# Post-norm attention and channel-mix layer: block 1's return moved ahead of tile 4's leaving, and kv products issued three tiles at a time

## The chip, the cores and the metric

The kernel runs on the 8 cores of one Trainium2 chip. Each core works alone on 2 of the 16 sequences (2048 tokens of 512 values). The time of a run is that of the slowest core, in microseconds (us) on the device.

## The reference, cut to what matters

```python
x = L0_attn_x                                       # (16, 1024, 512)
x = layernorm(x + attn(x))                          # first layer, its result is y
x = layernorm(x + channel_mix(x))                   # second layer

def attn(x):                                        # 16 heads of 32
    q, k, v = split(x @ Wqkv.T + bqkv)
    q, k = rope(rmsnorm(q, gq)), rope(rmsnorm(k, gk))
    qf, kf = relu(q), relu(k)
    vk  = einsum('bhlp,bhld->bhpd', [v, 1], kf)     # summed over the whole sequence: the kv products
    res = einsum('bhpd,bhld->bhlp', vk, qf)
    return rmsnorm((res[..., :-1] / (res[..., -1:] + eps)) @ Wout.T + bout, gout)

def channel_mix(x):                                 # x_prev: the token before
    xr, xk = mu_r*x + (1-mu_r)*x_prev, mu_k*x + (1-mu_k)*x_prev
    return sigmoid(xr @ W_r.T) * (relu(xk @ W_k.T)**2 @ W_v.T)
```

## The kernel before, in words

A core's 2048 tokens are 16 **tiles** of 128 tokens; 8 tiles are a sequence (TB = 8), two tiles are a **block** (BT = 2). Each float32 product is made of three reduced ones (high by high, high by low, low by high), so a product over four chunks of 128 is 12 matmuls. Four compute engines and the SP queue each walk through the same list of **slots** s, in an order written out per engine, and meet only at semaphores.

Slots 0 to 15 make q, k and v of tile s on TensorE (PE: `k_product`, `q_product`, `v_product`). ScalarE (ACT) takes v out of PSUM (`v_take`, three buffers of `v_ext`) and makes the key features (`k_features`, two buffers of `k_feat`, counted by `a_kf`); DVE and GpSimd (POOL) do the rotations in between. `kv_product(t)` adds tile t's key features times v into `psum_kv`: 16 small matmuls of 32 columns, one for each head, written as 32 in the trace. `kv_pair(s)` issues two tiles of them in every even slot; in slot 15 (LAST) tiles 14 and 15 come singly.

Nine slots later (ATTN_LAG) tile n = s - 9 passes the attention output: `q_transposes`, ACT `q_high`, DVE `q_low`, PE `o_product`, ahead of which ACT writes the bias (`o_bias`, counted by `a_po`). Tile s - 12 (Y_LAG) has its y ready: DVE `y_transpose` turns it inside 32 by 32 squares, SP `y_leave` writes it to DRAM (`y_mid`, 4 DMAs), and SP `y_return` reads it back (4 DMAs) with features on partitions, into `yT`, one of two buffers by block.

Slots 16 to 31 (from MIX_START = 16) do the channel mix of block b in slots 16 + 2b and 17 + 2b. The inputs of block b + 1 are mixed ahead of their use: ACT `before_part` reads `yT` after waiting on `y_back`, DVE `mixed` finishes them, `mixed_high` and `mixed_low` split them; then PE does `key_product(b + 1)`. In slot 17 the order on ACT is `q_high(8)`, four `before_part(1, ...)`, `o_bias(8)`; on PE it is `q_transposes(8)`, `value_product(0)`, `receptance_product(1)`, `o_product(8)`, `value_product(1)`; on DVE it is `o_norm(7)`, `q_low(8)`, `q_denominator(9)`, `mixed(1, ...)`, `h_stats`, `q_scale`, `mixed_low`, `y_transpose(5)` and the rest.

SP issues all loads and stores in one order. In slot 16 that is: the value weights after `t_kv` has counted 16 tiles, the residual load `x_res` of tile 7, `y_leave(4)` after DVE's `y_transpose(4)` (`d_yb`), then `y_return(2)` and `y_return(3)`, which are block 1. `y_return` of block 1 itself waits for its tiles to have left (`y_out`), for the last key rotation (`p_kr`, as `yT` lies over its buffers) and for POOL's `token_before(0)` (`p_c`).

The tiles of the first half and those of the mix lie over one another in one SBUF area (`area`), whose size is the larger of two sums: 9,656 words for the first half and 10,248 for the mix.

Of the kernel before, what the change touches and what calls it, by code (L numbers as in the profile page):

```python
# [31 lines left out]
P = 128  # L32
# [19 lines left out]
def postnorm_layer(nc, x, x_T, w_kqv, b_kqv, g_kq, w_out, b_out, g_out, w_ffn, mu_rk,  # L52
# [57 lines left out]
    with ctx:  # L110
# [17 lines left out]
        fold_lo = sb("fold_lo", [P, KC, D], F32R)  # L128


        qkv_words = 2 * KC * P + KC * BT + 5 * D + 7 * D + 3 * HEADS * EW + TB * 3 * HF + D
        mix_words = 2 * KC * (BLK + 1) + 3 * KC * BLK + 4 * PAIRS * BLK + 6 * D
        area = sb("area", [P, max(qkv_words, mix_words)])

# [5 lines left out]

        k_cos, k_sin = cut([P, D]), cut([P, D])
        bias_kqv = cut([P, 3, D])
        k_rot, k_feat = cut([P, D]), cut([P, 2, D])
        q_cos, q_sin = cut([P, D]), cut([P, D])
        gain_kq = cut([P, 2, D])
        cos_t = cut([P, TB, HF])
# [122 lines left out]
        def within(n, count):  # L269
            return n if 0 <= n < count else None  # L270
# [19 lines left out]
        @block.sync  # L290
        def _(sp):
            def load_x(s):
                if s >= 2:
                    sp.wait_ge(d_x, s - 1)
                sp.dma_start(xT_in[:, s % 2], x_T[s]).then_inc(x_loaded[s % 2], 16)

            def load_w(w, chunks=range(KC)):
                for c in chunks:
                    sp.dma_start(w_stage[w][c], w_kqv[c * P:(c + 1) * P, w * D:(w + 1) * D]) \
                        .then_inc(w_in[w][c], 16)  # L300

            def load_bias(w):
                sp.dma_start(bias_kqv[:, w], b_kqv[:, w]).then_inc(bias_in[w], 16)

            def load_gain(w):
                sp.dma_start(gain_kq[:, w], g_kq[:, w]).then_inc(gain_in[w], 16)

            def mix_weights(which, c):
                return w_ffn[(which * KC + c) * P:(which * KC + c + 1) * P, :]

            def y_leave(t):

                sp.wait_ge(d_yb, t + 1)
                for j in range(GROUPS):
                    sp.dma_start(y_mid[t, :, j], y_blocks[:, j]).then_inc(y_out, 16)

            def store_z(t):
                sp.wait_ge(a_zo, t + 1)
                sp.dma_start(out[t * P:(t + 1) * P, :], z_out[:, t % 2, :]).then_inc(stored[t % 2], 16)

            def y_return(t):

                b, i = divmod(t, BT)
                sp.wait_ge(y_out, 16 * GROUPS * (t + 1))
                if b == 0:
                    sp.wait_ge(d_x, TILES)
                elif b == 1:
                    sp.wait_ge(p_kr, TILES)
                need(sp, d_m, 2 * KC * (b - 1))
                need(sp, p_c, b)  # L330
                for g in range(GROUPS):
                    first = 1 + i * P + g * SQ_SIDE
                    sp.dma_start(yT[:, b % 2, :, first:first + SQ_SIDE],
                                 y_mid[t, g].rearrange("j f (c t) -> (j f) c t", t=SQ_SIDE)).then_inc(y_back[b % 2], 16)

            sp.dma_start(bias_row, b_kqv[0:1, WK]).then_inc(row_in, 16)
            load_x(0)
            load_w(WK)
            load_x(1)
            load_w(WQ, [0])  # L340
            load_bias(WQ)
            load_w(WQ, [1, 2, 3])
            load_w(WV)
            load_bias(WV)
            load_gain(WK)
            sp.dma_start(cos_t[:, :, :], rope_cos).then_inc(const_in, 16)
            sp.dma_start(sin_t[:, :, :], rope_sin).then_inc(const_in, 16)
            load_x(2)
            load_bias(WK)
            load_gain(WQ)  # L350
            sp.dma_start(ident[:, :], identity).then_inc(out_in, 16)
            sp.dma_start(bias_o[:, :], b_out).then_inc(out_in, 16)
            sp.dma_start(gain_o[:, :], g_out).then_inc(out_in, 16)
            sp.dma_start(mu[:, :, :], mu_rk).then_inc(out_in, 16)

            for s in range(SLOTS):
                if 0 < s and s + 2 < TILES:
                    load_x(s + 2)
                if s == 1:
                    sp.wait_ge(d_w[WK], KC)  # L360
                    for c in range(KC):
                        sp.dma_start(key_stage[c], mix_weights(1, c)).then_inc(key_in, 16)
                if s == 2:
                    for c in range(KC):
                        sp.dma_start(wo[:, c], w_out[c * P:(c + 1) * P, :]).then_inc(wo_in, 16)
                if s == MIX_START:

                    sp.wait_ge(t_kv, TILES)
                    for c in range(KC):
                        sp.dma_start(val_stage[c], mix_weights(2, c)).then_inc(val_in, 16)  # L370
                n = attn_tile(s)
                if n is not None:
                    need(sp, p_h, n - 1)
                    sp.dma_start(x_res[:, n % 2, :], x[n * P:(n + 1) * P, :]).then_inc(res_loaded[n % 2], 16)
                if s == MIX_START - 1:
                    for t in range(BT):
                        y_return(t)
                if s == TILES - 1:
                    sp.wait_ge(d_qs, REC_AFTER)
                    for c in range(KC):  # L380
                        sp.dma_start(rec_stage[c], mix_weights(0, c)).then_inc(rec_in, 16)
                if within(s - Y_LAG, TILES) is not None:
                    y_leave(s - Y_LAG)
                if s == MIX_START:
                    for t in range(BT):
                        y_return(BT + t)
                if s == MIX_START + 1:
                    y_return(2 * BT)
                t = within(s - MIX_START - 1, TILES)
                if s > MIX_START and within(s - Y_LAG, TILES) is not None:  # L390

                    y_return(s - Y_LAG)
                if t is not None and t < LAST:
                    store_z(t)
            sp.wait_ge(d_zo, 1)
            sp.dma_start(out[LAST * P:, HALVES[1]], z_out[:, LAST % 2, HALVES[1]]).then_inc(stored[LAST % 2], 16)
            sp.wait_ge(stored[0], 16 * (TILES // 2))
            sp.wait_ge(stored[1], 16 * (TILES // 2 + 1))

        @block.tensor  # L400
        def _(pe):
# [37 lines left out]
            def kv_product(s):  # L439

                seq, t = divmod(s, TB)
                pe.wait_ge(a_kf, s + 1)
                pe.wait_ge(a_v, s + 1)
                if t == 0:
                    need(pe, a_kd, seq)
                for c in range(KC):
                    for g in range(HC):
                        h = c * HC + g
                        last = nc.tensor.matmul(
                            kv_cols[g * DH:(g + 1) * DH, c, :], k_feat[:, s % 2, h * DH:(h + 1) * DH],  # L450
                            v_ext[:, s % 3, h, :], start=(t == 0 and c == 0), stop=(t == TB - 1),
                            skip_group_check=True, tile_position=(0, g * DH))
                last.then_inc(t_kv, 1)

            def kv_pair(s):

                if s % 2 == 0:
                    kv_product(s - 2)
                    kv_product(s - 1)

            def fold_transposes(seq):

# [106 lines left out]
            for s in range(2, MIX_START):  # L569
                n = attn_tile(s)  # L570
                k_product(s)
                if s < TB + 1:
                    q_product(s)
                    kv_pair(s)
                    v_product(s)
                elif s == TB + 1:

                    fold_transposes(0)
                    sums_broadcast(0)
                    q_product(s)  # L580
                    fold_product(0)
                    q_transposes(n)
                    v_product(s)
                    o_product(n)
                elif s < LAST:
                    q_product(s)
                    q_transposes(n)
                    kv_pair(s)
                    v_product(s)
                    o_product(n)  # L590
                else:

                    q_transposes(n)
                    kv_product(s - 1)
                    v_product(s)
                    q_product(s)
                    kv_product(s)
                    o_product(n)
            for s in range(MIX_START, SLOTS - 1):
# [32 lines left out]
        def _(act):  # L632
# [78 lines left out]
            def k_features(s):  # L711
# [3 lines left out]
                    act.wait_ge(p_rms, s + 1)  # L715
                else:
                    act.wait_ge(p_kl, 1)
                need(act, t_kv, s - 1)
                nc.scalar.activation(k_feat[:, s % 2], k_rot[:, :], ACT.Relu, scale=rms[:, s, SK:SK + 1]).then_inc(a_kf, 1)

            def take_kv(seq):

# [807 lines left out]
```

## Time and profile before

| what | value |
|---|---|
| three timed runs | 382.59, 363.33, 382.08 us; median 382.08 |
| the profiled execution's own time | 363.33 us |
| its span on the slowest core (core 0) | 361.5 us; the other seven 359.4 to 361.2 |
| busy, share of the span | PE 95%, PE weight loads 79%, DVE 75%, ACT 63%, POOL 48% |
| mean granted TensorE clock, core 0 | 0.981 |
| DMA | 30.84 MB, mean 85 GB/s |

The profile shows one execution, that of 363.33 us, on its slowest core; 1.8 us of that time lie outside the span. Times in the rows are us from the start of the span unless marked ns. PE's matmuls are pipelined: the distance between the starts of two is what one costs, not its printed length. The idle time ahead of an instruction stands in brackets with the engine that ended it.

### The profile page before, as it was taken

Reading aid. Unit: us, or ns where it says so; the run is one execution under the profiler, and the core shown is the slowest. Engines: PE = TensorE matmul, PEld = TensorE weight load, DVE = VectorE, ACT = ScalarE, POOL = GpSimd, SP = SyncE. Lnnn points to the kernel's source line nnn. Section 1 sums busy time; section 2 is a strip of 40 time slices with the busy share of each in tenths; the row PEclk is TensorE's granted clock in tenths of the full one; section 3 lists DMA queues with packets and bytes.
Section 4 is the critical chain, followed back from the end, with each engine's and each line's share of the span. In section 5 each row is a group of like instructions: output and inputs, shape, how many; then the busy total and the mean of one; then the engine's idle time right before and its main releaser. Section 6 shows DMA issues by size and latency. Waiting matters only on the chain.

```text
span 361.5 us, 6463 instructions; the slowest of 8 cores (359.4 to 361.5 us)
## 1 busy us (share of the span) xinstructions
PE 342.8 (95%) x2167; PEld 285.2 (79%) x2167; DVE 271.5 (75%) x472; ACT 228.2 (63%) x463; POOL 172.9 (48%) x279
## 2 busy tenths in 40 slices
PE   7999999999999999999999099999999999999993
PEld 5787888887688888887697079898898888988983
DVE  3768666555998987896699288899999967583835
ACT  4866656557665655655884157666876677584942
POOL 2027754444347556766662035448565465424231
PEclk9999999999999999999999869999999999999997
DMA  6996011102111121144400514143333432334011
GB/s 176 320 298 195 31 32 30 31 29 60 58 27 36 58 87 42 47 85 151 148 1 15 101 45 102 39 110 89 88 83 92 115 91 55 96 95 106 32 44 72
DMA packets 54947, 30.84 MB, mean 85 GB/s; under 512 B 35585, under 2 KB 44417, under 8 KB 54914
## 3 DMA queue, kind: packets, MB, share of 16 engines
q1 hardware_dynamic: 54770, 30.29, 31.3%
q8 instruction: 17, 0.28, 0.3%
q14 instruction: 16, 0.13, 0.1%
q10 hardware_dynamic: 144, 0.13, 0.1%
HBM read 22.03 MB, written 8.39 MB: 84 GB/s over the span
## 4 chain that ended last, share of the span: by engine, by line
PE 75%; issue 9%; DVE 5%; POOL 4%; ACT 3%; DMA 2%; SPq 1%; POOLq 0%; DVEq 0%; ACTq 0%
PE psum_q L417 7%; PE psum_q L414 7%; PE psum_q L416 7%; PE psum_k L416 6%; PE psum_k L414 6%; PE psum_k L417 6%; PE psum_v L414 5%; PE psum_v L416 5%; PE psum_v L417 5%; PE psum_o L414 4%; PE psum_o L416 4%; PE psum_o L417 4%; PE psum_t L501 2%; PE psum_kv L414 2%; PE psum_kv L417 2%
## 5 line engine op out<-in xcount | busy, mean ns | idle before, releaser
L1302 POOL TENSOR_TENSOR area<-area 128x256 f32<-128x256 f32 x32 | 24.1, 776 | 48.2 <-DVE area L1011 48.2
L1359 POOL TENSOR_SCALAR var_eps<-mean_var 128x1 f32<-128x1 f32 x31 | 9.6, 309 | 63.4 <-DVE mean_var L1079 62.4
L414 PE MATMUL psum_v<-wa_hi,area_r 128*128 128x512 f32 (+1 forms) x92 | 36.8, 400 | 0.0
L414 PE MATMUL psum_q<-wa_hi,key_hi 128*128 128x256 f32 x128 | 36.5, 285 | 0.0
L770 ACT ACTIVATE area<-area,mu_rest 128x256 f32<-128x256 f32 x56 | 24.2, 499 | 19.1 <-DMA area<-y_mid 19.1
L417 PE MATMUL psum_q<-wa_hi,key_lo 128*128 128x256 f32 x128 | 36.2, 283 | 0.0
L416 PE MATMUL psum_q<-wa_lo,key_hi 128*128 128x256 f32 x128 | 36.2, 283 | 0.0
L416 PE MATMUL psum_v<-wa_lo,area_r 128*128 128x512 f32 (+1 forms) x92 | 35.7, 388 | 0.0
L414 PE MATMUL psum_o<-fold_hi,qT_hi 128*128 128x512 f32 x64 | 26.6, 415 | 9.5 <-ACT psum_o L653 9.5
L417 PE MATMUL psum_v<-wa_hi,area_r 128*128 128x512 f32 (+1 forms) x92 | 35.5, 385 | 0.0
L1109 DVE SCALAR_TENSOR_TENSOR area<-area,mu 128x256 f32<-128x256 f32 x64 | 26.4, 473 | 10.5 <-ACT area L770 10.5
L1396 POOL TENSOR_TENSOR wa_lo<-area,wa_hi 128x512 fp32r<-128x512 f32 x16 | 22.5, 1426 | 20.0 <-ACT wa_hi L782 20.0
L1302 POOL TENSOR_TENSOR q_ring<-area 128x256 f32<-128x256 f32 x32 | 24.1, 773 | 13.3 <-DVE area L1011 13.3
L1354 POOL TENSOR_TENSOR h_sum<-h_sum,x_res 128x512 f32<-128x512 f32 x16 | 23.4, 1461 | 11.3 <-DVE h_sum L1072 11.3
L414 PE MATMUL psum_k<-wa_hi,area_r 128*128 128x512 f32 x64 | 25.2, 393 | 1.2 <-DVE wa_lo L981 1.2
L416 PE MATMUL psum_o<-fold_lo,qT_hi 128*128 128x512 f32 x64 | 25.9, 405 | 0.0
L417 PE MATMUL psum_o<-fold_hi,qT_lo 128*128 128x512 f32 x64 | 25.9, 404 | 0.0
L414 PE MATMUL psum_q<-wa_hi,area_r 128*128 128x512 f32 x64 | 25.3, 395 | 0.0
L416 PE MATMUL psum_k<-wa_lo,wa_hi 128*128 128x512 f32 x64 | 25.0, 390 | 0.0
L414 PE MATMUL psum_k<-wa_hi 128*128 128x512 f32 x64 | 24.9, 390 | 0.0
L417 PE MATMUL psum_q<-wa_hi,area_r 128*128 128x512 f32 x64 | 24.9, 390 | 0.0
L416 PE MATMUL psum_k<-wa_lo,area_r 128*128 128x512 f32 x64 | 24.9, 389 | 0.0
(188 smaller groups left out, 1033.4 us busy)
## 6 DMA issues: line engine op xcount, KB each, us to landing
area<-x_T SPq DMA_DIRECT2D x16, 256.0 KB, 2.8
x_res<-x SPq DMA_DIRECT2D x16, 256.0 KB, 3.3
y_mid<-y_blocks SPq DMA_DIRECT2D x64, 64.0 KB
area<-y_mid SPq DMA_DIRECT2D x64, 64.0 KB, 2.8
out<-area SPq DMA_DIRECT2D x15, 256.0 KB, 2.6
y<-w_kqv SPq DMA_DIRECT2D x8, 256.0 KB, 6.7
y<-w_ffn SPq DMA_DIRECT2D x6, 256.0 KB, 8.7
q_ring<-w_kqv SPq DMA_DIRECT2D x4, 256.0 KB, 8.5
```

Of the source, the lines that this page charges most:

```text
L414: nc.tensor.matmul(psum, lhs_hi(c), rhs_hi(c), start=(c == 0 and not onto), stop=False, skip_group_check=onto)
L416: nc.tensor.matmul(psum, lhs_hi(c), rhs_lo(c), start=False, stop=False, skip_group_check=onto)
L417: last = nc.tensor.matmul(psum, lhs_lo(c), rhs_hi(c), start=False, stop=(c == KC - 1), skip_group_check=onto)
L501: last = nc.tensor.transpose(chunks(psum_t)[:, c], q_scaled[:, n % 2, c * P:(c + 1) * P], ident[:, :])
L770: nc.scalar.activation((mix_k, mix_r)[i // KC][:, c], yT[:, b % 2, c, 0:BLK], ACT.Copy, scale=mu_rest[:, 1 - i // KC, c:c + 1]).then_inc(a ...
L1109: nc.vector.scalar_tensor_tensor(out=mix, in0=y_part, scalar=mu[:, 1 - i // KC, c:c + 1], in1=rest, op0=ALU.mult, op1=ALU.add).then_inc(d_ ...
L1302: last = nc.gpsimd.tensor_tensor(parts[0][:, :, side], parts[1][:, :, side], parts[2][:, :, 1 - side], ALU.add)
L1354: nc.gpsimd.tensor_tensor(h_sum[:, n % 2, :], h_sum[:, n % 2, :], x_res[:, n % 2, :], ALU.add) \
L1359: nc.gpsimd.tensor_scalar(var_eps[:, place, n:n + 1], mean_var[:, place, n, 1:2], LN_EPS, None, ALU.add).then_inc(eps_added, 1)
L1396: nc.gpsimd.tensor_tensor(xr_lo[:, c], mix_r[:, c], f32(xr_hi[:, c]), ALU.subtract).then_inc(p_ml, 1)
```

## The change

Three things, which touch SP, PE and ACT. On SP, `y_return(2)` and `y_return(3)` stand ahead of `y_leave(4)` in slot 16. On PE, `kv_group` issues tiles 0 to 2, 3 to 5 and 6 to 7 of a sequence in its slots 3, 6 and 8 (slots 11 and 14 in the second sequence); tiles 14 and 15 come together after slot 15's `q_product`, instead of tile 14 ahead of `v_product`. `k_feat` gets a third buffer, with which `k_features` waits for one kv product less; the first half's sum of words becomes 10,168.

```diff
-        qkv_words = 2 * KC * P + KC * BT + 5 * D + 7 * D + 3 * HEADS * EW + TB * 3 * HF + D
+        qkv_words = 2 * KC * P + KC * BT + 5 * D + 8 * D + 3 * HEADS * EW + TB * 3 * HF + D
...
-        k_rot, k_feat = cut([P, D]), cut([P, 2, D])
+        k_rot, k_feat = cut([P, D]), cut([P, 3, D])
...
+                if s == MIX_START:
+
+                    for t in range(BT):
+                        y_return(BT + t)
                 if within(s - Y_LAG, TILES) is not None:
                     y_leave(s - Y_LAG)
-                if s == MIX_START:
-                    for t in range(BT):
-                        y_return(BT + t)
...
-                            kv_cols[g * DH:(g + 1) * DH, c, :], k_feat[:, s % 2, h * DH:(h + 1) * DH],
+                            kv_cols[g * DH:(g + 1) * DH, c, :], k_feat[:, s % 3, h * DH:(h + 1) * DH],
...
-            def kv_pair(s):
-
-                if s % 2 == 0:
-                    kv_product(s - 2)
-                    kv_product(s - 1)
+            def kv_group(s):
+
+                done = (s - 1) % TB + 1
+                if done in (3, 6, 8):
+                    for t in range(s - (2 if done == 8 else 3), s):
+                        kv_product(t)
...
-                    kv_pair(s)
+                    kv_group(s)
...
                     q_transposes(n)
-                    kv_product(s - 1)
                     v_product(s)
                     q_product(s)
+                    kv_product(s - 1)
                     kv_product(s)
                     o_product(n)
...
-                need(act, t_kv, s - 1)
-                nc.scalar.activation(k_feat[:, s % 2], k_rot[:, :], ACT.Relu, scale=rms[:, s, SK:SK + 1]).then_inc(a_kf, 1)
+                need(act, t_kv, s - 2)
+                nc.scalar.activation(k_feat[:, s % 3], k_rot[:, :], ACT.Relu, scale=rms[:, s, SK:SK + 1]).then_inc(a_kf, 1)
```

## Rows read from the trace of the kernel before

**Rows 1.** PE in order of time around slot 17: start, length, operation, idle before.
```profile
198.45 0.39 PE L416 MATMUL psum_k<-wa_lo,wa_hi 128*128 128x512 f32 x1
198.68 0.39 PE L417 MATMUL psum_k<-wa_hi,wa_lo 128*128 128x512 f32 x1
208.52 0.77 PE L414 MATMUL psum_o<-fold_hi,qT_hi 128*128 128x512 f32 x1 [9.45 <-ACT psum_o L653]
...
216.88 0.60 PE L501 MATMUL psum_t<-ident,q_scaled 128*128 128x128 f32 x4
```

**Rows 2.** The chain of work that ended last, 184 to 217 us: start, length, what.
```profile
195.20 0.63 DVE y_blocks L1089
```

**Rows 3.** ACT in order of time, slot 17.
```profile
193.45 0.59 ACT L756 ACTIVATE qT_hi<-psum_t 128x512 fp32r<-128x512 f32 x1
206.19 1.71 ACT L770 ACTIVATE area<-area,mu_rest 128x256 f32<-128x256 f32 x4 [12.15 <-DMA area<-y_mid]
```

**Rows 4.** The SP queue in order of time: DMAs issued in slot 16.
```profile
172.36 1.76 SPq L370 DMA_DIRECT2D area<-w_ffn  x4
...
198.16 5.27 SPq L333 DMA_DIRECT2D area<-y_mid  x8
```

**Rows 5.** POOL in order of time: the memset of token_before(0), behind the last key rotation.
```profile
172.11 0.10 POOL L1378 MEMSET area<- 128x4 f32 x1
```

**Rows 6.** Stretches of core 0: busy time by engine, then the granted clock (1.00 is full).
```profile
208.50:216.90 8.40, 8.38 (x25) 6.64 (x26) 7.50 (x15) 4.42 (x10) 3.48 (x8) 0.64 0.21 48
216.90:308.00 91.10, 91.10 (x517) 79.89 (x516) 81.57 (x149) 64.69 (x126) 51.87 (x81) 1.00 0.36 88
```

**Rows 7.** DVE in order of time, slots 17 to 22.
```profile
199.34 0.25 DVE L1053 RECIPROCAL den<-den 128x16 f32<-128x16 f32 x1
206.73 1.68 DVE L1109 SCALAR_TENSOR_TENSOR area<-area,mu 128x256 f32<-128x256 f32 x4 [7.13 <-ACT area L770]
...
210.95 0.70 DVE L1089 STREAM_TRANSPOSE y_blocks<-y 128x512 f32<-128x512 f32 x1
...
215.65 0.75 DVE L1072 SCALAR_TENSOR_TENSOR h_sum<-psum_o,rms,gain_o 128x512 f32<-128x512 f32 x1 [0.29 <-POOL rms L1348]
...
241.66 0.73 DVE L1072 SCALAR_TENSOR_TENSOR h_sum<-psum_o,rms,gain_o 128x512 f32<-128x512 f32 x1
```

**Rows 8.** The same DVE instruction one pair of slots on (tile 12).
```profile
264.32 0.73 DVE L1072 SCALAR_TENSOR_TENSOR h_sum<-psum_o,rms,gain_o 128x512 f32<-128x512 f32 x1
```

**Rows 9.** PE at the head of slot 20, and that slot's o_product.
```profile
239.88 0.60 PE L501 MATMUL psum_t<-ident,q_scaled 128*128 128x128 f32 x4
...
246.07 0.40 PE L414 MATMUL psum_o<-fold_hi,qT_hi 128*128 128x512 f32 x1
```

**Rows 10.** All 16 of one DVE line: shortest, median and longest in ns.
```profile
L1041 DVE SCALAR_TENSOR_TENSOR q_prod<-q_ring,k_sum x16: 646/682/1607, 92.5 to 276.5; 128x512 f32<-128x512 f32 x16
```

**Rows 11.** DVE: the second mixed_low of block 7.
```profile
337.69 0.69 DVE L1116 TENSOR_TENSOR wa_lo<-area,wa_hi 128x512 fp32r<-128x512 f32 x1 [0.53 <-ACT wa_hi L782]
```

**Rows 12.** PE: the first matmul of key_product(7).
```profile
339.01 0.28 PE L414 MATMUL psum_q<-wa_hi,key_hi 128*128 128x256 f32 x1
```

**Rows 13.** PE around the kv products of slot 2 (first two rows) and slot 4.
```profile
30.63 0.39 PE L417 MATMUL psum_q<-wa_hi,area_r 128*128 128x512 f32 x1
...
32.32 0.50 PE L414 MATMUL psum_v<-wa_hi,area_r 128*128 128x512 f32 x1
...
48.53 0.39 PE L417 MATMUL psum_q<-wa_hi,area_r 128*128 128x512 f32 x1
48.85 0.77 PE L449 MATMUL psum_kv<-area 128*32 128x33 f32 x64
49.55 0.50 PE L414 MATMUL psum_v<-wa_hi,area_r 128*128 128x512 f32 x1
49.88 0.39 PE L416 MATMUL psum_v<-wa_lo,area_r 128*128 128x512 f32 x1
```

**Rows 14.** ACT: the key features of tile 3, for slot 4's pair.
```profile
45.21 0.71 ACT L719 ACTIVATE area<-area,rms 128x512 f32<-128x512 f32 x1
```

More of the change, by code:

```diff
@@ L381, in _ @@
                         sp.dma_start(rec_stage[c], mix_weights(0, c)).then_inc(rec_in, 16)
-                if within(s - Y_LAG, TILES) is not None:
-                    y_leave(s - Y_LAG)
                 if s == MIX_START:
@@ L386, in _ @@
                         y_return(BT + t)
+                if within(s - Y_LAG, TILES) is not None:
+                    y_leave(s - Y_LAG)
                 if s == MIX_START + 1:
@@ L587, in _ @@
                     q_transposes(n)
-                    kv_pair(s)
+                    kv_group(s)
                     v_product(s)
```

## The prediction

> **What bounds the kernel now.** I read the busy shares first, then the chain of waits, then each engine in order of time around the places that the diff touches. The chain lies on PE for nearly all of slots 2 to 14 and 18 to 29, so there only PE's own work counts. It leaves PE at two places, from slot 15 into 17 and in the last 15 us. The reader is to see the pause in slot 17: PE ends `receptance_product(1)` one matmul of 0.23 after 198.68, at 198.9, and `o_product(8)` starts at 208.52, released by ACT's `o_bias(8)`; 9.6 us of nothing [rows 1]. ACT was free from 194.0 and stood 12.15 us in front of block 1's first `before_part`, for the DMA into `yT` [rows 3]. SP had issued that DMA only after `y_leave(4)`, whose tile DVE turned at 195.20 [rows 2], though it reads tiles 2 and 3; its eight issues run from 198.16 without a gap [rows 4]. So block 1 waited behind tile 4 for no data of tile 4. All eight cores show this pause.
>
> The granted clock after it is 0.64, and it is 1.00 again from 216.9 on [rows 6]: part of that stretch ran at 1.2 GHz, after PE had stood idle. From 208.52 to 216.88 PE does 24 matmuls [rows 1], which at 0.23 each are 5.5 us; they took 8.36, so 2.8 us went there.
>
> **The sum's base.** The trace is of the execution of 363.33 us (span 361.5 and 1.8 around it). The median of the three runs is 382.08, which no trace here accounts for; my forecast is for an execution like the profiled one. About 2%, 7 us, is what a measurement of this kernel tells from no change.
>
> **The returns moved ahead.** Removed from the path: the wait for tile 4. SP is free in slot 16 after the value weights, issued from 172.36 for 1.76 us [rows 4], and one `x_res` load that I take at one such issue: about 174.7. The other conditions hold by then or soon: `p_kr` and `p_c` by POOL's memset at 172.11, which follows the last key rotation in POOL's order [rows 5]; tile 3 left in slot 15, ahead of the weights in the same queue. From turning tile 4 to ACT's start, a leaving, eight returns and both landings took 206.19 - 195.83 = 10.4 us [rows 2, 3]. Even if tile 3 needed all of this after 172.4, and then the eight issues of 5.3 us and a landing within 3 us followed, block 1 would be there at 191; by the likelier reckoning at 174.7 + 5.3 + 3 = 183. ACT asks at 194.0. The cover is 3 to 11 us. The eight DMAs (64 KB each) now land near the value weights, not beside tile 4; `y_leave(4)` still waits for 195.8 and is not held up; tile 8's `x_res`, behind them in the queue, goes out 5 us earlier.
>
> What is late next in slot 17: ACT does four `before_part` (1.7 us [rows 3]) to 195.8, then `o_bias(8)`, which wants DVE's `o_norm(7)`; that and `q_low(8)` stand right behind the turning that ended at 195.8 [rows 2], about 0.65 us each, so both are done by 197.1. PE arrives at 198.9: no wait. **Gain 9.6**, and with no idle time ahead there is no reason in the rows for the lower clock: **2.8** more (bounds 0 and 2.8). PE's slot 18 begins at 216.88 - 12.4 = 204.5.
>
> DVE cannot follow that far. It lost 7.13 us in the pause, not 12.4; its `mixed(1)` now starts at 199.6, behind `q_denominator(9)`, and from there to `o_norm(8)` of slot 18 it needs the same 8.9 us [rows 7]: 208.5, so 4.0 behind PE's slot, where before it was 1.2 ahead (215.65 against 216.88). The pair of slots 18 and 19 took DVE 26.0 us with its waits [rows 7], the next pair 22.66 with hardly one [rows 7, 8]; PE needs 239.88 - 216.88 = 23.0 [rows 1, 9]. I take 23.5 for the first pair, near the steady one, as the waits were on PE, which is now ahead, plus 0.9 for one long `q_prod` [rows 10]. Slot 20 then starts at 227.5 on PE and at 232.0 on DVE; `q_low(11)` ends some 2 us later, 234.0, while PE comes to `o_product(11)` 6.19 us into the slot [rows 9], at 233.7. That is a wait of 0.3 (bounds 0 and 2.8, if the pair takes 26.0). Afterwards DVE wins 0.34 per pair, but stays 4.2 behind where it was 1.78 [rows 7, 9]: 2.4 later to slot 24. The y it turns late leaves and returns late, tile after tile on SP, and reaches block 7, whose second `mixed_low` ended at 338.38 [rows 11] and is wanted six matmuls of 0.12 after 339.01, at 339.73 [rows 12]: 1.35 to spare, so about 1.1 of wait. **Given back 1.4** (bounds 0 and 4).
>
> A row on DVE's pace: `q_prod` takes 646 ns at its shortest and 1607 at its longest [rows 10], and the long ones start beside a large POOL operation. The Trainium skill (SBUF — State Buffer, Who interferes with whom) states a lock there: a DVE instruction with two SBUF inputs and a GpSimd one that reads SBUF exclude each other, and the second is blocked for the whole of the first. By that rule DVE's pair would grow with each new meeting, not by a share; the trace agrees as far as 0.96 us of extra length goes. What it would do here is the first rival.
>
> **The kv groups.** Slot 2 is special: from the last q matmul to the first v matmul 1.69 us pass [rows 13] instead of 0.23, as PE waits for the features of tile 1. The first v matmul itself costs 0.1 more than 0.23, so 1.57. Slot 4's pair costs 49.55 - 48.53 - 0.23 and 0.1, 0.89, of which 0.70 are the two products [rows 13]. A third tile adds 0.35, so a group of three costs 1.24. First sequence: 1.57 + 3 x 0.89 = 4.24 becomes 2 x 1.24 + 0.89 = 3.37. Second, up to slot 14: 3 x 0.89 becomes 2 x 1.24, taken at slot 4's price. In all **1.1** (bounds 0, if a wait at tile 2's features takes slot 2's place, and 1.6). The merged pair of slot 15 saves another 0.3 on PE, but there the chain runs from `k_product(15)` through DVE, POOL and ACT, so I count nothing. Does a group find its features? Its last tile is s - 1, as in a pair: slot 4's were made by 45.92 [rows 14] for a start at 48.85, 2.9 us to spare. The third buffer lets `k_features` wait for less and covers the longer life of a tile's features; `v_ext` has three already. The SBUF area doesn't grow, as the mix needs more words than 10,168.
>
> **Sum:** 9.6 + 2.8 + 1.1 - 1.4 = 12.1; 363.33 - 12.1 = **351.2**.
>
> **Rivals.**
> *DVE becomes the bound.* For it: it starts 4 us behind, and 22.66 of 23.0 leaves it little. Against: the steady pairs do fit. If pairs take 24.5 (23.5 and one more long meeting), PE follows by 1.5 in each of three pairs: 4.5 given back beside the 1.4, so 355.7; at 26.0 it is 9.0, and 360.2. The lock named above is this rival's mechanism.
>
> *The returns are not early.* If tile 3's landing, or something that shares the queue with the value weights, holds them until after tile 4, only the groups are left: 362.2. Against it stand the 3 to 11 us of cover; for it only that I see no row of tile 3's landing.
>
> *Slower: the pause comes again at each later block.* Block 2 needs tile 5, turned on DVE 4.22 + 0.63 us after 199.6 [rows 7], at 204.5; the same loop of 10.4 ends at 214.9, and ACT asks at about 216, half a pair after 204.5. If the loop is later than that by x, PE pauses x and restarts slowly (2.8) at blocks 2, 3 and 4: 3 (x + 2.8) exceeds the 13.5 won from x = 1.7 on, and x = 4 gives 370. Against: PE would have to outrun the loop by more at each block, while one pause gives DVE and SP the time back.
>
> **How the numbers follow.** Forecast 0.74 (351.2; by itself 348.5 to 354, with each bound on its own); DVE as the bound 0.13; returns not early 0.06; slower 0.03; 0.04 for better than 348.5, where waits vanish and the groups save their most. The range 348 to 356.5 takes in the forecast and most of the first rival, about 0.85. Faster by over 2% means below 356.1: 0.74 + 0.04 + 0.09 of the first rival = 0.87. Within 2%: the rest of it and the second rival, 0.10. Slower: 0.03.
>
> **What would show it.** On SP: eight returns issued at about 175, ahead of the four leavings at 195.8. On ACT: no wait at `before_part(1)`. On PE: no gap over 1 us in slot 17 and a granted clock of 1.00 between 195 and 215; slot 18 beginning 12 to 14 us earlier. Small PE waits for DVE (`q_low`) near slot 20 and for `mixed_low` in the last four slots, about 1.4 together. kv groups of about 1.05 in slots 3, 6, 11 and 14, no wait in slot 2. A gap in slot 17 that stays, or PE waits for DVE of more than 4 us, would prove me wrong.

## The result, and the profile after

The changed kernel takes 353.07, 352.05, 353.13 and 352.36 us beside 363.33 and 363.05 us for the kernel before on the same chip: a ratio of 0.971 (95% interval 0.968 to 0.974), faster by 10.5 us between the medians. Runs in which a die ran at a lower clock (382.59 and 382.08 before, 372.21 after) are left out here; the median of 382.08 that stood over the prediction was one of them. Against the profiled execution before, 363.33, the forecast change was -12.1 and the measured one 353.07 - 363.33 = -10.3.

The profiled execution after is the one of 353.07, span 351.3. Its cores end at different times, which matters below (the view of cores, cut):

```profile
core 1: 351.3 us, clock 0.995
...
core 3: 348.0 us, clock 1.000
core 4: 351.3 us, clock 0.998
```

All rows below are of core 1, the slowest, unless another is named. First SP in slot 16, in order of time (start, length, line, operation, how many):

```profile
171.23 1.75 SPq L370 DMA_DIRECT2D area<-w_ffn  x4
...
173.57 6.62 SPq L333 DMA_DIRECT2D area<-y_mid  x8
195.06 2.31 SPq L315 DMA_DIRECT2D y_mid<-y_blocks  x4
```

The eight returns of block 1 go out at 173.57, 21.5 us ahead of tile 4's leaving; before they followed it, at 198.16 [rows 4]. The leaving is not held up. ACT, in slot 17:

```profile
193.13 1.70 ACT L772 ACTIVATE area<-area,mu_rest 128x256 f32<-128x256 f32 x4
195.69 0.60 ACT L655 ACTIVATE psum_o<-bias_o 128x512 f32<-128x512 f32 x1 [0.86 <-DVE h_sum L1074]
```

No bracket stands behind block 1's first `before_part`: the wait of 12.15 [rows 3] is gone. ACT waits 0.86 for DVE's `o_norm(7)` ahead of `o_bias(8)` instead, the next condition in line, and is done at 196.3, before PE comes. PE, at the end of `receptance_product(1)`, at `o_product(8)` and at the head of slot 18:

```profile
197.86 0.39 PE L418 MATMUL psum_k<-wa_hi,wa_lo 128*128 128x512 f32 x1
198.08 0.39 PE L415 MATMUL psum_o<-fold_hi,qT_hi 128*128 128x512 f32 x1
...
203.53 0.60 PE L503 MATMUL psum_t<-ident,q_scaled 128*128 128x128 f32 x4
```

From 197.86 to 198.08 is the ordinary 0.22 of one matmul, where 9.6 us of nothing lay [rows 1]. The slot's 24 matmuls take 203.53 - 198.08 = 5.45 instead of 8.36, and slot 18 begins 216.88 - 203.53 = 13.35 earlier. The windows (busy time and count of PE, weight load, DVE, ACT, POOL; then the granted clock, the DMA share and GB/s) show full clock throughout:

```profile
195.00:215.00 20.00, 20.00 (x115) 17.54 (x114) 19.62 (x36) 11.96 (x24) 10.57 (x15) 1.00 0.40 89
...
309.00:335.00 26.00, 23.91 (x148) 21.08 (x148) 17.49 (x33) 17.68 (x36) 8.82 (x12) 1.00 0.26 64
```

In the first row PE has no idle time, where before the clock stood at 0.64 [rows 6]. In the second, near the end, 2.1 of 26 us are idle. So the gain is complete by slot 18 and some of it is given back at the end. PE at the head of slot 24, at the `key_product`s of blocks 6 and 7 and at the first matmul behind block 7's; then, of the kernel before (core 0), the head of slot 24 and the same last matmul:

```profile
272.53 0.60 PE L503 MATMUL psum_t<-ident,q_scaled 128*128 128x128 f32 x4
...
309.36 0.36 PE L415 MATMUL psum_q<-wa_hi,key_hi 128*128 128x256 f32 x1 [0.20 <-DVE wa_lo L1118]
...
328.20 0.36 PE L415 MATMUL psum_q<-wa_hi,key_hi 128*128 128x256 f32 x1 [1.51 <-DVE wa_lo L1118]
...
329.34 0.39 PE L415 MATMUL psum_q<-wa_hi,key_hi 128*128 128x256 f32 x1 [0.19 <-DVE wa_lo L1118]
...
334.48 0.40 PE L415 MATMUL psum_k<-wa_hi 128*128 128x512 f32 x1
```

```profile
285.88 0.60 PE L501 MATMUL psum_t<-ident,q_scaled 128*128 128x128 f32 x4
...
344.77 0.40 PE L414 MATMUL psum_k<-wa_hi 128*128 128x512 f32 x1
```

Slot 24 begins at 272.53, 13.35 earlier than before (285.88), so nothing was lost from slot 18 to there. Before, `key_product(7)` began at 339.01 [rows 12], 53.13 behind the head of slot 24; here 328.20 - 272.53 = 55.67. On all eight cores it was 53.13 before; after, it is 55.19, 55.67, 53.91, 53.13, 55.68, 55.52, 53.86 and 53.13 for cores 0 to 7. Cores 3 and 7, which lose nothing at that matmul, have the spans of 348.0; cores 1 and 4, which lose most, have 351.3. What is lost is one thing, in the last four slots, and it differs by core.

DVE's `o_norm` of tiles 8 and 14, six slots apart; that of tile 14 before; and POOL's and DVE's rows of slot 19:

```profile
207.15 0.73 DVE L1074 SCALAR_TENSOR_TENSOR h_sum<-psum_o,rms,gain_o 128x512 f32<-128x512 f32 x1
...
275.86 0.73 DVE L1074 SCALAR_TENSOR_TENSOR h_sum<-psum_o,rms,gain_o 128x512 f32<-128x512 f32 x1
```

```profile
286.98 0.73 DVE L1072 SCALAR_TENSOR_TENSOR h_sum<-psum_o,rms,gain_o 128x512 f32<-128x512 f32 x1
```

```profile
218.63 1.30 POOL L1356 TENSOR_TENSOR h_sum<-h_sum,x_res 128x512 f32<-128x512 f32 x1
```

```profile
219.06 1.41 DVE L1043 SCALAR_TENSOR_TENSOR q_prod<-q_ring,k_sum 128x512 f32<-128x512 f32 x1
```

Three pairs of slots take DVE 275.86 - 207.15 = 68.71, 22.90 each, and PE 272.53 - 203.53 = 69.00, 23.00 each. DVE's `o_norm` starts 3.62 behind the head of slot 18 on PE (before 1.23 ahead of it) and 3.33 behind that of slot 24 (before 1.10); this distance is called its lag below. `q_prod` takes 1.41 in each odd slot, where it meets POOL's residual sum, and 0.68 in each even one. The Trainium skill (SBUF — State Buffer, Who interferes with whom) describes this as an exclusive lock on a port pair that DVE and GpSimd share; the rows agree in kind, an addition of 0.73 per meeting, and the pairs still fit into PE's.

The chain that ended last, by engine, is where the page shows the new order of things:

```profile
PE 41%; DVE 24%; DMA 10%; issue 9%; SPq 8%; ACT 3%; POOL 3%; DVEq 0%; POOLq 0%; ACTq 0%
```

Followed back from the end it runs through PE to the wait at 329.34, then through SP and its DMAs to 287, then through DVE to slot 17. PE, on the chain before for nearly all of that way, has no idle time from 195 to 309; the chain names DVE only because the tile that DVE turned late is what PE waited for at the very end. SP's part of it, and ACT's first `before_part` of block 7; then the first leaving and that `before_part` in the kernel before, on core 0:

```profile
287.69 2.33 SPq L315 DMA_DIRECT2D y_mid<-y_blocks  x4
292.64 2.54 SPq L333 DMA_DIRECT2D area<-y_mid  x4
295.22 0.60 SPq L319 DMA_DIRECT2D out<-area  x1
295.87 2.34 SPq L315 DMA_DIRECT2D y_mid<-y_blocks  x4
301.45 2.52 SPq L333 DMA_DIRECT2D area<-y_mid  x4
...
319.80 2.53 SPq L333 DMA_DIRECT2D area<-y_mid  x4
```

```profile
325.09 1.72 ACT L772 ACTIVATE area<-area,mu_rest 128x256 f32<-128x256 f32 x4 [4.68 <-DMA area<-y_mid]
```

```profile
298.60 2.27 SPq L315 DMA_DIRECT2D y_mid<-y_blocks  x4
```

```profile
334.20 1.71 ACT L770 ACTIVATE area<-area,mu_rest 128x256 f32<-128x256 f32 x4 [3.54 <-DMA area<-y_mid]
```

This is a series in SP's own order, four times over: leaving issued (2.3), its landing (292.64 - 290.02 = 2.6 for tile 12, 3.1 to 3.3 for the later ones), return issued (2.5; 3.4 for tile 14), store issued (0.6), next leaving. On core 3 the landings are 2.6 to 2.9. From the first leaving's issue to block 7's first `before_part` core 1 takes 325.09 - 287.69 = 37.4 and core 3 34.6; before, core 0 took 334.20 - 298.60 = 35.6. Over the eight cores it is 34.6 to 37.7 here and was 34.6 to 36.3 before. A long series does not belong to a core: core 1, which takes 37.4 here, took 34.7 before.

kv: PE in slot 3, and the one new small wait, in slot 10:

```profile
38.71 0.39 PE L418 MATMUL psum_q<-wa_hi,area_r 128*128 128x512 f32 x1
39.03 1.07 PE L450 MATMUL psum_kv<-area 128*32 128x33 f32 x96
40.03 0.50 PE L415 MATMUL psum_v<-wa_hi,area_r 128*128 128x512 f32 x1
...
111.02 0.50 PE L415 MATMUL psum_o<-fold_hi,qT_hi 128*128 128x512 f32 x1 [0.29 <-DVE qT_lo L1068]
```

A group of three costs 40.03 - 38.71 - 0.23 = 1.09, and 0.1 at the first v matmul, 1.19; a pair cost 0.89 [rows 13]. There is no stop in slot 2 any more.

### The profile page after: what moved, and what is told of

It reads as the page before. It is cut to its first block, busy times and chain, and to the rows that moved or that the text cites. A ratio compares the mean times of both kernels' runs of the same rounds, so it can differ in the third digit from the quotient of the medians.

```text
span 351.3 us, 6463 instructions; the slowest of 8 cores (348.0 to 351.3 us)
## 1 busy us (share of the span) xinstructions
PE 340.1 (97%) x2167; PEld 282.9 (81%) x2167; DVE 272.2 (77%) x472; ACT 226.9 (65%) x463; POOL 174.0 (50%) x279
## 4 chain that ended last, share of the span: by engine, by line
PE 41%; DVE 24%; DMA 10%; issue 9%; SPq 8%; ACT 3%; POOL 3%; DVEq 0%; POOLq 0%; ACTq 0%
DMA y_mid<-y_blocks 6%; PE psum_q L415 4%; PE psum_q L418 4%; PE psum_q L417 4%; SPq L333 4%; PE psum_k L415 4%; PE psum_k L418 4%; PE psum_k L417 4%; PE psum_v L415 3%; DVE area L1111 3%; PE psum_v L418 3%; PE psum_v L417 3%; DVE stats L1079 3%; SPq L315 3%; DVE q_prod L1043 2%
## 5 line engine op out<-in xcount | busy, mean ns | idle before, releaser
L1361 POOL TENSOR_SCALAR var_eps<-mean_var 128x1 f32<-128x1 f32 x31 | 11.4, 368 | 63.3 <-DVE mean_var L1081 62.5
L784 ACT ACTIVATE wa_hi<-area 128x512 fp32r<-128x512 f32 x32 | 19.4, 623 | 15.4 <-DVE area L1111 15.4
L415 PEld LDWEIGHTS psum_q<-wa_hi,key_hi 128*128 128x128 f32 x128 | 24.5, 191 | 3.4 <-issue 2.5
L415 PE MATMUL psum_o<-fold_hi,qT_hi 128*128 128x512 f32 x64 | 25.6, 400 | 0.3 <-DVE qT_lo L1068 0.3
L417 PE MATMUL psum_o<-fold_lo,qT_hi 128*128 128x512 f32 x64 | 25.0, 391 | 0.0
```

Source lines behind the costliest of these rows:

```text
L415: nc.tensor.matmul(psum, lhs_hi(c), rhs_hi(c), start=(c == 0 and not onto), stop=False, skip_group_check=onto)
L417: nc.tensor.matmul(psum, lhs_hi(c), rhs_lo(c), start=False, stop=False, skip_group_check=onto)
L784: nc.scalar.activation(hi[:, c:c + 2], mix[:, c:c + 2], ACT.Copy).then_inc(a_m, 1)
L1361: nc.gpsimd.tensor_scalar(var_eps[:, place, n:n + 1], mean_var[:, place, n, 1:2], LN_EPS, None, ALU.add).then_inc(eps_added, 1)
```

## The experiments

**The move alone.** The kernel before with the leaving put behind the returns:

```
-                if within(s - Y_LAG, TILES) is not None:
-                    y_leave(s - Y_LAG)
                 if s == MIX_START:
                     for t in range(BT):
                         y_return(BT + t)
+                if within(s - Y_LAG, TILES) is not None:
+                    y_leave(s - Y_LAG)
```

> The kernel before with the two returns ahead of tile 4's leaving and nothing else. If the pause in slot 17 came from the place in SP's queue alone, PE's o_product(8) follows receptance_product(1) without a gap, the clock stays at 1.00 there, and slot 18 begins some 12.4 us earlier than before; with about 3 us given back in the last four slots, as after the whole change, the time is 9 to 10 us below before (ratio 0.973 to 0.976). If the groups had a part in the pause (the features or the count of kv products held the returns back), a gap of several us stays in slot 17 and the ratio is above 0.98.

Measured: 354.74, ratio 0.973 (0.969 to 0.977). On no core is there a gap ahead of `o_product(8)`, and `key_product(7)` comes 54.95 to 55.91 behind the head of slot 24. The move alone makes nearly the whole change, and the loss at the end with it.

**The groups alone.** The changed kernel with the returns put back behind the leaving (the same lines the other way round):

> The whole change but with the returns left behind tile 4's leaving: only the kv groups and the third buffer. The forecast's price is 1.1 us up to slot 15; the trace of the changed kernel suggests 0.8, as PE waited 0.3 us for q_low in slot 10. The pause in slot 17 stays near 9.5 us. Ratio 0.996 to 0.999. If the groups cost or win more than their switches, the ratio leaves 0.994 to 1.001.

Measured: 363.63, ratio 0.9967 (0.9948 to 0.9987), 1.2 us by that (0.5 to 1.9). The pause is as it was; PE of this kernel:

```profile
208.40 0.76 PE L414 MATMUL psum_o<-fold_hi,qT_hi 128*128 128x512 f32 x1 [9.78 <-ACT psum_o L654]
```

**The clock behind the pause.** The kernel before, with 38 matmuls of ones into a PSUM bank that is free there, filling the pause; nothing is left out:

```
+                    if b == 0:
+                        pe.wait_ge(a_g, 1)
+                        for _ in range(38):
+                            nc.tensor.matmul(psum_r[0][:, :], ones_r[:, 0:P], ones_r[:, :], start=True, stop=True)
```

> The kernel before, with 38 matmuls of ones added on PE in the pause of slot 17 (their result goes to a free PSUM bank and is read by nobody). The pause keeps its length, as block 1 still comes behind tile 4. If the 2.8 us behind the pause are the clock that PE lost while idle, the granted clock stays at 1.00 from 208 to 217 and the 24 matmuls take 5.5 us instead of 8.4: slot 18 begins 2.5 to 2.9 us earlier after o_product(8)'s start, and the time falls by 2 to 3 us (ratio 0.991 to 0.995), less what the tail gives back. If those matmuls were slow for another reason (a wait on their operands, say), the 24 still take about 8.4 us and the ratio is 1.00.

Measured: 362.26, ratio 0.9949 (0.9924 to 0.9973), 1.9 us (1.0 to 2.8). PE, and the window from the pause's end (columns as above):

```profile
200.11 8.82 PE L630 MATMUL psum_k<-ones_r 128*128 128x512 f32 x38
210.02 0.47 PE L414 MATMUL psum_o<-fold_hi,qT_hi 128*128 128x512 f32 x1 [1.10 <-ACT psum_o L657]
...
215.59 0.60 PE L501 MATMUL psum_t<-ident,q_scaled 128*128 128x128 f32 x4
```

```profile
208.50:216.90 8.40, 7.30 (x38) 5.87 (x38) 8.30 (x19) 6.53 (x15) 2.73 (x5) 1.00 0.09 24
```

With the pause as long but PE busy in it, the 24 matmuls behind it run at full clock and take 5.57 instead of core 0's 8.36: the 2.8 of the prediction's term. That core's was the largest price: on the eight cores the 24 took 7.02 to 8.36 before, and 5.52 to 5.57 here, so the whole kernel won less, 1.9.

**Is it DVE's lag?** The changed kernel with less work on DVE. It leaves out half of the heads in the query denominators of tiles 10 to 15:

```
+                w = D // 2 if n > ATTN_LAG else D
-                nc.vector.scalar_tensor_tensor(out=q_prod[:, :], in0=q, ...
+                nc.vector.scalar_tensor_tensor(out=q_prod[:, 0:w], in0=q[:, 0:w], ...
-                nc.vector.tensor_reduce(den[:, 0, :], by_head(q_prod[:, :]), ...
+                nc.vector.tensor_reduce(den[:, 0, 0:w // DH], by_head(q_prod[:, 0:w]), ...
```

> The whole change, with half of DVE's denominator work left out for tiles 10 to 15: q_prod and its reduction cover 8 of 16 heads, and the other heads use older sums. It takes about 0.65 us off DVE in each of the slots 18 to 23, nearly 4 us together. Theory: DVE's being 3.3 us behind PE at slot 24 (1.1 before the change) is what makes block 7 late; with the lag down to 1.1 or less, the waits ahead of key_product(6) and (7) go and the time is 2 to 3 us below the changed kernel's (ratio to before 0.962 to 0.966). Rival: the loop on SP and its landings got longer by themselves in the changed kernel; then the waits ahead of key_product(7) stay above 1 us and the time falls by less than 1 us.

Measured: 352.1, ratio 0.964 (0.960 to 0.968), against 354.74 for the move alone on that chip. Its `o_norm`s of tiles 8 and 10:

```profile
207.30 0.73 DVE L1077 SCALAR_TENSOR_TENSOR h_sum<-psum_o,rms,gain_o 128x512 f32<-128x512 f32 x1
...
229.41 0.73 DVE L1077 SCALAR_TENSOR_TENSOR h_sum<-psum_o,rms,gain_o 128x512 f32<-128x512 f32 x1
```

This pair takes 22.11, 0.8 less than in the changed kernel and not the 1.3 expected, but DVE catches up to 1.05 to 1.29 behind PE at slot 24, which is the 1.10 of before, and `key_product(7)` comes at 53.13 to 53.93. SP's series is as long here (35.2 to 37.6) as in the changed kernel, so it was not shortened: the loss at the end comes from DVE's lag. A longer series alone costs little: with the groups alone, where the pause stays and DVE's lag is the 1.1 of before, it takes 35.7 to 37.0 and `key_product(7)` comes at 53.13 to 53.16.

**What does the lag go through?** First try, the store of z taken out of the series by putting it ahead of the return, into the wait for the leaving's landing:

```
+                early = s >= MIX_START + 8 and within(s - Y_LAG, TILES) is not None
+                if early:
+                    store_z(t)
                 if s > MIX_START and within(s - Y_LAG, TILES) is not None:
                     y_return(s - Y_LAG)
-                if t is not None and t < LAST:
+                if t is not None and t < LAST and not early:
                     store_z(t)
```

> The whole change, and from slot 24 on SP issues the store of a finished tile between a tile's leaving and its return, while it waits for the leaving to land, not behind the return. Theory: the 3 us given back after slot 24 are the late y of tiles 12 to 15, passed on by the loop of leaving, landing and return on SP. Each turn of the loop loses one store's issue of 0.65 us, so block 6 comes 0.6 and block 7 up to 1.9 us earlier, PE's waits ahead of key_product(6) and (7) shrink from 0.5 and 1.7 to at most 0.5 in all on the slowest core, and the time is 1 to 2 us below the changed kernel's (ratio to before 0.965 to 0.968). Rival: the loop is bound by landings and by DVE's turning, not by SP's issues; then the order of the stores changes nothing and the time is that of the changed kernel, ratio 0.971.

Measured: 354.21, ratio 0.971 (0.967 to 0.974), no gain. But this run doesn't tell theory and rival apart, as the trace shows. SP's waits from 284 to 325 us on core 5, its slowest (what waited for what: us in all, times, longest):

```profile
SPq L319 <- ACT area L807: 9.2, 3, 3.5
...
SPq L333 <- DMA y_mid<-y_blocks: 1.9, 1, 1.9
```

SP now stands 9.2 us in front of three stores, for ACT's z, and only 1.9 for a landing. The store was moved into a wait, and brought a wait of its own that ends as late: tile 13's leaving had landed by 300.99, when DVE turned the next tile, and its return went out at 302.25, behind the store.

Second try, each store one slot later, when its z is long made, between the leaving and the return:

```
+                tail = s >= MIX_START + ATTN_LAG - 1
+                if tail and t > ATTN_LAG - 2 and t - 1 < LAST and s - Y_LAG <= TILES:
+                    store_z(t - 1)
                 ...
+                late = tail and s - Y_LAG < TILES
-                if t is not None and t < LAST:
+                if t is not None and t < LAST and not late:
                     store_z(t)
```

> From slot 24 each block's store is issued one slot late, behind the leaving and ahead of the return, so that it is long ready and its 0.65 us of issue lies inside the wait for the leaving's landing. Theory (SP's series of leaving, landing, return and store is what the last tiles go through): three turns lose 0.65 each, block 7's first before_part starts about 2 us earlier than in the changed kernel, key_product(7) at 53.1 to 53.7 behind the head of slot 24 instead of 53.1 to 55.7, and the time is 1 to 2 us below the changed kernel's, 352 to 353 (ratio about 0.967). Rival (the landing is what sets the turn, and a store's 256 KB beside it lengthens it by as much): landings of 3.2 us and more on every core, key_product(7) where it was, 354, ratio 0.972.

Measured: 351.93, ratio 0.965 (0.963 to 0.967). SP on core 1:

```profile
287.75 2.33 SPq L315 DMA_DIRECT2D y_mid<-y_blocks  x4
...
295.15 2.32 SPq L315 DMA_DIRECT2D y_mid<-y_blocks  x4
297.52 0.52 SPq L319 DMA_DIRECT2D out<-area  x1
300.73 2.53 SPq L333 DMA_DIRECT2D area<-y_mid  x4
...
317.65 2.53 SPq L333 DMA_DIRECT2D area<-y_mid  x4
```

The first leaving goes out at the same time as in the changed kernel (287.69), the landings are no shorter (300.73 - 297.47 = 3.3), and the last return goes out at 317.65 instead of 319.80, 2.15 earlier: three stores of 0.65 less in the series are 1.95 of it. `key_product(7)` comes at 53.1 to 53.9 on all cores. So the lag reaches PE through SP's series, and it is the series that is worth shortening, the stores in it included.

**The series cut in two.** The changed kernel; from slot 24 on tiles 12 and 13 leave and then both return, then 14 and 15:

```
-                    y_return(s - Y_LAG)
+                    tail = s >= MIX_START + ATTN_LAG - 1
+                    if tail and s % 2 == 1:
+                        y_return(s - Y_LAG - 1)
+                    if not tail or s % 2 == 1:
+                        y_return(s - Y_LAG)
```

> The whole change, and from slot 24 on SP issues the leavings of a block's two tiles first and then both returns (12 and 13 leave, then both return; 14 and 15 likewise). A leaving then no longer stands behind the return of the tile before it. Theory: the late y of tiles 12 to 15 costs PE through this loop, whose turns are bound by a leaving that queues behind a return; block 6 is complete some 2 us earlier and block 7 some 5 us earlier, the waits ahead of key_product(6) and (7) vanish on every core (key_product(7) 53.1 us after slot 24's head everywhere), and the time is 2 to 3 us below the changed kernel's (ratio to before 0.961 to 0.966). Rival: the landings themselves bound the loop, as in the run with the stores moved; then the order does nothing and the ratio stays at 0.971.

Measured: 351.23, ratio 0.9639 (0.9619 to 0.9660); the changed kernel again on the same chip:

> The changed kernel as it is, on the same chip as the others, for comparison: ratio to before 0.968 to 0.974; key_product(7) 53.1 to 55.7 us after the head of slot 24, by core, with the latest cores setting the time; DVE 3.3 us behind PE at slot 24 on every core.

Measured: 354.07, ratio 0.9723 (0.9695 to 0.9751), with `key_product(7)` at 53.48 to 55.60. The pairing lowers the ratio by 0.0084, 2.8 us between the medians, and is ahead of both kernels; from the late stores' 0.965, taken on another chip, these runs do not tell it apart. SP on core 1, and the first matmul of `key_product(7)`:

```profile
288.02 2.33 SPq L315 DMA_DIRECT2D y_mid<-y_blocks  x4
290.40 0.52 SPq L319 DMA_DIRECT2D out<-area  x1
293.68 2.26 SPq L315 DMA_DIRECT2D y_mid<-y_blocks  x4
296.05 5.70 SPq L333 DMA_DIRECT2D area<-y_mid  x8
...
310.25 2.24 SPq L315 DMA_DIRECT2D y_mid<-y_blocks  x4
312.61 5.16 SPq L333 DMA_DIRECT2D area<-y_mid  x8
```

```profile
326.10 0.28 PE L418 MATMUL psum_q<-wa_hi,key_hi 128*128 128x256 f32 x1
```

The last returns are out at 317.8 instead of 322.3, although the first leaving is no earlier; `key_product(7)` comes at 53.13 on six cores, 53.47 and 53.97 on the other two, while DVE lags by 3.3 on all of them, as in the changed kernel. The series takes 31.9 to 33.1.

**The same pairing on the kernel before:**

> The kernel before, with the same pairing of leavings and returns from slot 24 on and nothing else. If the tail's waits come from DVE's lag, which the kernel before does not have (1.1 us at slot 24 and key_product(7) 53.1 us after it on all cores), the pairing gains nothing here: ratio 0.998 to 1.002. If the loop on SP costs time by itself, the kernel before gains from it too: ratio below 0.996.

Measured: 363.9, ratio 0.9988 (0.9970 to 1.0005): no gain clear of the noise. The series was shortened here too, to 31.7 to 33.4, but `key_product(7)` stays at 53.13 on all cores: without DVE's lag the series has slack, and shortening it is worth nothing.

**Pairing and lighter DVE together,** again without half of the heads in the denominators of tiles 10 to 15:

> The whole change with the paired tail, and half of DVE's denominator work left out for tiles 10 to 15 as before (8 of 16 heads; the others use older sums). Theory: DVE's lag cost time only through the leaving and returning of tiles 12 to 15; with these paired it is covered, so a lighter DVE gains nothing more: ratio within 0.002 of the paired tail's 0.964. Rival: the lag costs PE elsewhere too (the last block's statistics, a wait that is not in the lists); then the ratio falls below 0.961.

Measured: 351.31, ratio 0.9637 (0.9610 to 0.9664), the same as the pairing alone within 1 us. `key_product(7)` comes at 53.13 on all cores, so of the lag the pairing alone leaves the 0.3 and 0.8 on its two late cores, which the time does not show. No other way from the lag to PE shows.

## Why the prediction was right and wrong

*Base.* The forecast was made against the profiled 363.33 and holds against it alone. Read against the median of 382.08 that stood beside it, 351.2 would be a fall of 30.9, three times the one measured; no term of the sum stands for the difference of these two times.

*Gain 9.6, the pause.* Right. The returns were issued at 173.57 (forecast 174.7), the cover held, and no gap is left ahead of `o_product(8)`. The next wait in line, ACT's for `o_norm(7)`, came as 0.86 and ended before PE needed it.

*Gain 2.8, the clock.* Right for core 0, and shown by itself: the filled pause brought the 24 matmuls from 8.36 to 5.57, and 1.9 us of the time. The size was read from the core that had paid most; the others' 24 had taken 7.02 to 8.11.

*Gain 1.1, the groups.* Nearly. 1.2 by the run with the groups alone; in the changed kernel's trace 0.8 by slot 15 (the transposes ahead of it begin at 164.41 against 165.25, of which 0.08 lies in the start). The stop in slot 2 went, a group costs 1.19 against 1.24, and 0.29 came back as a wait for `q_low` in slot 10. The terms won together by slot 18 are 13.35 against 13.5 forecast.

*Given back 1.4.* Here the prediction failed, with 3.1 in its place. Of its two parts, the 0.3 at `o_product(11)` didn't come at all: DVE's first pair took 22.90, not 23.5, and PE passes slot 20 without a wait. The part at block 7, forecast as 1.1, was 3.06 on the slowest core: slot 24 stood 13.35 ahead, the matmul behind `key_product(7)` 344.77 - 334.48 = 10.29. The lag of DVE was sized well (2.2 more, against 2.4), in part by luck: the forecast had one long `q_prod` in the first pair and none after it, while there is one in every pair, and three pairs took 68.71 against the forecast's 23.5 + 2 x 22.66 = 68.82.

The step that failed is behind the lag. The prediction passed the lag on one for one, set it against the slack of one core's tail (1.35, from `mixed_low` at 338.38 to its use at 339.73 on core 0), and stopped: the series on SP between the two, about 36 us long, got no term of its own, as if it were as long on every core. It is not, and the slowest core sets the time. On core 1 tile 12's leaving starts 15.16 behind the head of slot 24 (before, on core 0, 12.72), 2.44 more, and the series takes 1.8 longer than core 0's before: 2.44 + 1.8 - 1.35 = 2.89. Measured at the matmul that uses the second `mixed_low` it is 2.96 (329.34 is 56.81 behind the head of slot 24; 339.73 was 53.85). Of the 3.06, 2.54 had come by the first matmul of `key_product(7)` and 0.52 comes inside that product, which takes 334.48 - 328.20 = 6.28 instead of 5.76, with a second wait and a slower start behind each. On cores 3 and 7 the same lag meets series of 34.6 and 34.8, and `key_product(7)` starts no later behind slot 24 than before. Of the 1.9 us between 351.2 and 353.07, 1.7 are this term's. The bounds given for the term, 0 and 4, hold this.

*DVE as the bound.* Didn't happen: 22.90 in 23.00, no PE wait from slot 18 to 26. The share of DVE on the chain of waits, 24%, looks like it, and the lighter DVE run is faster; but the pairing, which leaves DVE as it is, wins as much, and both together win no more.

*Returns not early; the pause again at later blocks.* Neither came; PE has no idle time from 195 to 309.

What stays open: why the landings of the same 64 KB DMAs are 2.6 to 2.9 on some cores and up to 3.5 on others, and why a core that has short ones in one execution (core 1 before, 2.6 to 2.9) has longer ones in another. No run here separates the cores' shares of the memory from what each core's own queue carries.

## What to carry to other kernels

When a long pause of the main engine is removed, an engine that used it to catch up can fall behind; follow what that engine feeds to its last consumer, every step and queue on the way, and set its new lag against the slack of the worst core, not of the one on the page. A queue that issues, waits for the landing and issues again is a series: each instruction in it counts once its slack is used up, and putting two transfers out before waiting for either cost nothing here and took a landing out of each pair. Before moving an instruction into another's wait, check that its own condition is long met there, as the two placements of the same store show (no gain, and 2 us).

## What the runs showed of the hardware

The same leaving of four DMAs of 64 KB took from 2.5 to 3.5 us from its last issue to the release of the next instruction, on different cores and in different slots of one execution of the changed kernel; each of its issues took about 0.6 us of the SP queue's own time (2.3 us for four).
